# Placed query weights at the entry of the second attention layer, and projections moved between its scores

**Profiler page.** One profiled execution on the slowest core, in us unless ns is written; L12 is line 12 of the kernel. 1 busy time (PEld: TensorE's weight loads), 2 busy tenths in 40 slices (PEclk: granted clock), 3 DMA queues, 4 the chain that ended last, 5 costly groups with the idle time before them and its releaser, 6 DMA issues. The chain is left out here.

```text
span 561.0 us, 9958 instructions; the slowest of 8 cores (555.7 to 561.0 us)
## 1 busy us (share of the span) xinstructions
PE 515.0 (92%) x3536; PEld 343.8 (61%) x3536; DVE 381.6 (68%) x1011; ACT 303.3 (54%) x410; POOL 275.2 (49%) x154
## 2 busy tenths in 40 slices
PE   3799999978899999999999989989999999999893
PEld 1688788867567676665488977655454545454331
DVE  0654235435687878762689864888898998998655
ACT  1422221114665756664042233159999899899970
POOL 0311113003897989986122012429769659677411
PEclk9799999996999999999999999969999999999997
DMA  7942179610553535720685735942241340400000
GB/s 192 291 154 73 39 170 198 146 62 10 135 123 86 136 91 129 161 93 3 222 271 182 212 97 75 180 105 32 31 59 16 46 52 9 45 2 1 1 1 37
DMA packets 28158, 55.64 MB, mean 99 GB/s; under 512 B 5597, under 2 KB 17694, under 8 KB 26190
## 3 DMA queue, kind: packets, MB, share of 16 engines
q1 hardware_dynamic: 20190, 47.75, 36.3%
q10 hardware_dynamic: 7920, 7.26, 5.0%
HBM read 36.11 MB, written 7.02 MB: 77 GB/s over the span
## 5 line engine op out<-in xcount | busy, mean ns | idle before, releaser
L1616 DVE CUSTOM_DVE_ANT_0 tile_b<-l_psR,maskN 128x400 f32<-128x400 f32 (+1 forms) x256 | 132.7, 570 | 19.4 <-PE l_psR L1715 18.5
L1531 POOL TENSOR_TENSOR l_pt<-l_pt,l_maskT 128x1024 f32<-128x1024 f32 x50 | 118.0, 2397 | 53.1 <-ACT l_pt L1571 53.1
L835 DVE TENSOR_REDUCE l_acc<-l_psR 128x1 f32<-128x424 f32 (+1 forms) x160 | 87.3, 590 | 26.6 <-PE l_psR L943 26.4
L682 POOL TENSOR_TENSOR l_pair_sums<-l_pt 128x1024 f32<-128x1024 f32 x31 | 73.7, 2381 | 37.9 <-ACT l_pt L772 37.5
L772 ACT ACTIVATE l_pt<-l_psB 128x1024 f32<-128x1024 f32 x64 | 65.6, 1026 | 29.4 <-PE l_psO L982 15.0
L1715 PE MATMUL l_psR<-split_w,qst 64*128 64x400 f32 (+1 forms) x256 | 74.7, 422 | 5.3 <-DVE l_acc L1616 2.7
L1586 ACT ACTIVATE l_pt<-l_pt 128x1024 f32<-128x1024 f32 (+1 forms) x73 | 75.6, 1063 | 1.2 <-POOL l_pt L1531 0.3
L1715 PEld LDWEIGHTS l_psR<-split_w,qst 64*128 64x128 f32 x256 | 38.5, 188 | 58.4 <-DVE l_acc L1616 48.1
L673 POOL TENSOR_TENSOR l_tok<-hT,l_tok 128x1024 fp32r<-128x1024 f32 (+1 forms) x9 | 18.3, 2030 | 86.2 <-ACT l_tok L748 86.2
L943 PE MATMUL l_psR<-l_kst,l_qst 128*128 128x424 f32 (+1 forms) x160 | 53.7, 392 | 6.3 <-issue 3.3
L1768 PE MATMUL l_psO<-l_pt,V 128*32 128x512 f32 (+1 forms) x416 | 58.7, 604 | 0.1
(11 more groups left out here) (157 smaller groups left out, 802.5 us busy)
## 6 DMA issues: line engine op xcount, KB each, us to landing
l_kst<-l_later_keys SPq DMA_DIRECT2D x36, 264.1 KB, 4.6
mid_w<-in_w SPq DMA_DIRECT2D x32, 256.0 KB, 3.6
l_later_keys<-tile_c ACTq DMA_DIRECT2D x24, 256.0 KB, 5.1
split_w<-proj SPq DMA_DIRECT2D x48, 100.1 KB, 3.8
l_kst<-proj SPq DMA_DIRECT2D x12, 264.1 KB, 4.7
l_qst<-proj SPq DMA_DIRECT2D x64, 32.0 KB, 2.5
maskN<-in_maskN SPq DMA_DIRECT2D x2, 800.5 KB, 8.6
hT<-in_ctxT SPq DMA_DIRECT2D x2, 800.0 KB, 17.5
```

Of the source, the lines that this page charges most:

```text
L682: pool.tensor_tensor(pair_sums[:, i, :], pt[:, (full - 1) % NPT0, :], pt[:, full % NPT0, :], ALU.add).then_inc(s_pairs, 1)
L835: dve.tensor_reduce(acc[:, h % 2, qt, c:c + 1], psR[:, ring[at] % NR, 0:w], AX.X, ALU.max).then_inc(s_red, 1)
L1531: pool.tensor_tensor(probabilities(n, r), probabilities(n, r), mask_of(t, r), ALU.add).then_inc(s_padd, 1)
L1616: dve.tensor_tensor_reduce(junk[:, n % 2, 0:hi - lo], bank(at)[:, 0:hi - lo], maskN[:, qt % QT, lo:hi], 1.0, -3e38, ALU.add, ALU.max, acc[ ...
```

**Old kernel.**

- median of 3 runs: 564.53 us (562.94 to 578.36)
- profiled execution: 562.79 us, span 561.0 us
- PE busy: 515.0 us (92%)
- VectorE (DVE) busy: 381.6 us (68%)
- ScalarE (ACT) busy: 303.3 us (54%)
- GpSimd (POOL) busy: 275.2 us (49%)
- mean granted TensorE clock, core 6: 0.970

**Reference program.**

```python
# layer 0, its end
out = rmsnorm(attn_out, postnorm_w)
out = gelu(out @ mlp_w1 + mlp_b1) @ mlp_w2 + mlp_b2
x = out + residual
...
# layer 1
q = x @ Wq + bq
k = ctx @ Wk + bk
v = ctx @ Wv + bv
q = q.reshape(b, l, KVH, GROUPS, HD).transpose(0, 2, 3, 1, 4)
k = k.reshape(b, s, KVH, HD).transpose(0, 2, 1, 3)
v = v.reshape(b, s, KVH, HD).transpose(0, 2, 1, 3)
scores = einsum('bkgld,bksd->bkgls', q, k) * scale + mask
attn = softmax(scores, axis=-1)
out = einsum('bkgls,bksd->bkgld', attn, v) @ Wo + bo
...
```

**Change tried.**

- The weights of query groups 0 and 1 are also laid out by the host so that one product puts the queries of the first key head into the rows of their stack (`wqp`, `bqp`). ScalarE writes the stack's first slot from there, and VectorE subtracts in the rows of the low part. No DMA copy stands between projection and score for that head.
- All four query groups are projected in full in the ramp; before, two were projected in the middle block and two in the ramp.
- Of the 13 value tiles, four are early as before, one stands ahead of the transposes of `x1` and one behind them, and seven are in the ramp; before, five stood behind the queries and four in the ramp. What is left of the ramp when the first "B" is reached is put ahead of it.
- The keys of the first head are copied to their stack right behind the issue of the last MLP weight; for that the stack slot lies elsewhere (`key_slot`) and `w2s` has a tile of its own.
- The stack's zeros and ones are set by GpSimd: one key slot at the start of the middle block, the rest in layer 1. ScalarE's rounding of `maskP` comes after the second query group.

```diff
-EARLY_V, RAMP_V = 4, 4
-RAMP_Q = (2, 3)
+EARLY_V, GAP_V = 4, 2
+RAMP_V = T1 - EARLY_V - GAP_V
...
 def with_ramp(plan):
-    work = [("v", t) for t in range(T1 - RAMP_V, T1)]
-    for i, g in enumerate(RAMP_Q):
-        work[3 * i:3 * i] = [("q", g, 0), ("q", g, 1)]
+    q = [[("q", g, half) for half in range(2)] for g in range(KO)]
+    v = [("v", t) for t in range(T1 - RAMP_V, T1)]
+    work = q[0] + q[1] + v[:2] + q[2] + v[2:4] + q[3] + v[4:]
     out = []
     for item in plan:
+        if item[0] == "B":
+            out += work
+            work = []
         out.append(item)
         if item[0] == "A" and sum(x[0] == "A" for x in out) % 3 == 0 and work:
             out.append(work.pop(0))
...
# middle, SyncE
+            if f == NW:
+                sp.dma_start(wqp[:, :, :, :], ios["wqp"]).then_inc(s_wqp, 16)
...
+        sp.wait_ge(s_ones, 1)
+        sp.wait_ge(s_split, 4 - EARLY_J)
+        copy_keys(sp, kst, k1, 0, s_k1)
         for q in range(QT):
             sp.dma_start(keep["maskN"][:, q, :], ios["maskN"][q]).then_inc(s_mn1, 16)
...
-        sp.wait_ge(s_ones, 1)
-        sp.wait_ge(s_split, 4 - EARLY_J)
-        copy_keys(sp, kst, k1, 0, s_k1)
-        sp.wait_ge(s_zeros, 1)
-        sp.wait_ge(s_split, kq[("Q", 1)])
-        copy_queries(sp, qst, q1, 0, s_stack, (0,))
...
# middle, ScalarE
-                m = kq[item]
-                if m > 2:
-                    act.wait_ge(s_split, m - 2)
                 act.wait_ge(s_pre, 1)
-                for out in (q1[:, i, 0, :], val[:, m % 2, 0:L]):
-                    mm = act.activation(out, src[:, 0:L], ACT.Identity, bias=bqs[:, i:i + 1], scale=D1 ** -0.5)
-                mm.then_inc(s_sfree, 1)
+                act.wait_ge(s_split, 4 - EARLY_J)
+                act.activation(qst[:, 0, i * L:i * L + L], src[:, 0:L], ACT.Identity, bias=bqs[:, KO + i:KO + i + 1], scale=D1 ** -0.5)
+                act.activation(val[:, i, 0:L], src[:, 0:L], ACT.Identity, bias=bqs[:, KO + i:KO + i + 1], scale=D1 ** -0.5)\
+                   .then_inc(s_placed_hi, 1)
...
# middle, VectorE
-        dve.memset(qst[:, :, :].bitcast(F32), 0.0).then_inc(s_zeros, 1)
-        for t in range(EARLY_V, T1 - RAMP_V):
+        for t in range(EARLY_V, EARLY_V + GAP_V):
             values(t)
+        for j in range(2):
+            dve.wait_ge(s_placed_hi, j + 1)
+            for lo in (32, 96):
+                part = qst[lo:lo + 32, 0, j * L:j * L + L]
+                dve.tensor_tensor(part, val[lo:lo + 32, j, 0:L], part.bitcast(F32), ALU.subtract).then_inc(s_placed, 1)
...
# middle, TensorE
         down(NF - 1)
+        for t in range(EARLY_V, EARLY_V + GAP_V // 2):
+            value(t)
...
+        for t in range(EARLY_V + GAP_V // 2, EARLY_V + GAP_V):
+            value(t)
         pe.wait_ge(s_sfree, na[("XT", QT - 1)])
-        pe.wait_ge(s_wq1, 16)
-        for g in range(KO - len(RAMP_Q)):
-            dst = bank_s(("Q", g))
+        pe.wait_ge(s_wqp, 16)
+        for j in range(2):
+            dst = bank_s(("Q", j))
             for ko in range(KO):
-                mm = pe.matmul(dst[:, 0:L], wq1[:, ko, g * P:(g + 1) * P], x1T[:, ko, :], start=(ko == 0), stop=(ko == KO - 1))
+                mm = pe.matmul(dst[:, 0:L], wqp[:, j * 2 + ko // 2, ko % 2, :], x1T[:, ko, :], start=(ko == 0), stop=(ko == KO - 1))
             mm.then_inc(s_s, 1)
-        for t in range(EARLY_V, T1 - RAMP_V):
-            value(t)
...
+def key_slot(kv):
+    return (kv + 2) % KSLOTS
...
# layer 1, SyncE: masks first, then the stacks
-        copy_queries(sp, qst, q1, 1, s_stack)
-        sp.wait_ge(s_ones, KSLOTS)
-        copy_keys(sp, kst, k1, 1, s_k)
         sp.dma_start(placed, ios["place"]).then_inc(s_place_in, 16)
...
-        copy_queries(sp, qst, q1, 2, s_stack)
+        sp.wait_ge(s_ones, 2)
+        copy_keys(sp, kst, k1, 1, s_k)
+        sp.wait_ge(s_zeros, 1)
+        sp.wait_ge(s_q, 2)
+        copy_queries(sp, qst, q1, 1, s_stack)
+        sp.wait_ge(s_ones, KSLOTS)
         copy_keys(sp, kst, k1, 2, s_k)
-        for p in range(3, SLOTS):
+        for p in range(2, SLOTS):
             copy_queries(sp, qst, q1, p, s_stack)
```

More of the change, by code:

```diff
@@ L103 @@
 CONST_AT, CONSTS = {}, 0
-for name, w in (("ident", P), ("sel", 128), ("b1", NF), ("bq1", KO), ("bk1", 1), ("bq0", KO), ("bk0", KO), ("tcol", 4)):
+for name, w in (("ident", P), ("sel", 128), ("b1", NF), ("bq1", KO), ("bk1", 1), ("bqp", 2), ("bq0", KO), ("bk0", KO), ("tcol", 4)):
     CONST_AT[name] = (CONSTS, w)
     CONSTS += w
-L1_SEMAPHORES = ["wo_in", "maskN_in", "bc_in", "stack_ones", "stack_zeros", "m_full", "a_full", "a_reduced",
+L1_SEMAPHORES = ["wo_in", "maskN_in", "bc_in", "stack_ones", "stack_zeros", "placed_hi", "placed_queries", "m_full", "a_full", "a_reduced",
                  "nmax", "max_hi", "max_hilo", "b_full", "masked", "exp", "pv", "maskP_bounded", "maskP_hi",
@@ L1034, in middle @@
     w1, w2 = sb("w1", [P, NW, D]), sb("w2", [P, NW, D])
-    split_w = keep["split_w"][:, 0:8 * D].rearrange("p (w a c n) -> p w a c n", w=2, a=2, c=2)
-    w1s, w2s = split_w[:, 0], split_w[:, 1]
+    w1s = keep["split_w"][:, 0:4 * D].rearrange("p (a c n) -> p a c n", a=2, c=2)
+    w2s = sb("w2s", [P, 2, 2, D], F32R)
+    wqp = keep["tile_b"][:, 2:4, :].rearrange("p a (j k n) -> p (a j) k n", j=2, k=2)
     xo, yn = sb("xo", [P, QT, D]), sb("yn", [P, QT, D])
@@ L1043, in middle @@
     kst, qst = key_stacks(keep["split_w"]), keep["qst"]
-    s_ones, s_zeros = sem("l1_stack_ones"), sem("l1_stack_zeros")
+    s_ones, s_placed_hi, s_placed = sem("l1_stack_ones"), sem("l1_placed_hi"), sem("l1_placed_queries")
+    s_wqp = sem("mid_placed_weights_in")
     hb = sb("hb", [P, 2, L])
@@ L1066, in middle @@
     for_act = [("J", c) for c in range(EARLY_J, 4)] + [("T", q) for q in range(QT)] + [("H", f) for f in range(NF)] \
-        + [("XT", q) for q in range(QT)] + [("Q", g) for g in range(KO) if g not in RAMP_Q]
+        + [("XT", q) for q in range(QT)] + [("Q", j) for j in range(2)]
     for_dve = [("O", q) for q in range(QT)] + [("V", t) for t in range(T1 - RAMP_V)]
@@ L1070, in middle @@
     nv = {x: i + 1 for i, x in enumerate(for_dve)}
-    kq = {x: i + 1 for i, x in enumerate([x for x in for_act if x[0] in "JQ"])}
     block = ctx.enter_context(nc.Block())
@@ L1104, in _ @@
         pool.memset(V1[:, :, :, D1:2 * D1], 1.0).then_inc(s_one, 1)
+        pool.memset(kst[:, key_slot(0), :].bitcast(F32), 1.0).then_inc(s_ones, 1)
         pool.memset(mhalf[:, :], -0.5).then_inc(s_half, 1)
@@ L1108, in _ @@
         pool.tensor_tensor(rs[:, :], rs[:, :], mhalf[:, :], ALU.pow).then_inc(s_rs, 1)
+        for n, c in enumerate(range(EARLY_J, 4)):
+            lo, hi = PR0[c], PR0[c + 1]
+            pool.wait_ge(s_sfree, na[("J", c)])
+            pool.tensor_tensor(k1[:, 1, lo:hi], val[:, n % 2, 0:hi - lo], k1[:, 0, lo:hi].bitcast(F32), ALU.subtract).then_inc(s_split, 1)
         for raw in raw_masks(keep)[0:len(PE_KT) - RAW_LATE]:
@@ L1111, in _ @@
             pool.tensor_scalar(raw, raw, LOWEST, None, ALU.max).then_inc(s_low, 1)
[L1112 to L1127, removed]
     @block.scalar
@@ L1138, in _ @@
                 lo, hi = PR0[i], PR0[i + 1]
-                for out in (k1[:, 0, lo:hi], val[:, kq[item] % 2, 0:hi - lo]):
+                for out in (k1[:, 0, lo:hi], val[:, (i - EARLY_J) % 2, 0:hi - lo]):
                     mm = act.activation(out, src[:, 0:hi - lo], ACT.Identity, bias=bk[:, 0:1])
@@ L1162, in _ @@
                                ACT.Copy).then_inc(s_sfree, 1)
-        act.wait_ge(s_zeros, 1)
-        act.wait_ge(s_split, kq[("Q", 1)])
-        copy_queries(act, qst, q1, 0, s_stack, (1,))
     @block.vector
     def _(dve):
-        dve.tensor_scalar(bqs[:, :], bq[:, :], D1 ** -0.5, None, ALU.mult).then_inc(s_pre, 1)
+        dve.tensor_scalar(bqs[:, 0:KO], bq[:, :], D1 ** -0.5, None, ALU.mult)
+        dve.tensor_scalar(bqs[:, KO:KO + 2], keep["bqp"][:, :], D1 ** -0.5, None, ALU.mult).then_inc(s_pre, 1)
         dve.wait_ge(s_x, 16)
@@ L1353, in copy_keys @@
         for half in (0, 64):
-            sp.dma_start(kst[half + row:half + row + 16, kv % KSLOTS, 0:N1].bitcast(F32),
+            sp.dma_start(kst[half + row:half + row + 16, key_slot(kv), 0:N1].bitcast(F32),
                          k1[16 * kv:16 * kv + 16, part, :].bitcast(F32)).then_inc(s_k[kv % KSLOTS], 16)
@@ L1419, in layer1_attention @@
     s_place_in, s_place = sem("l1_place_in"), sem("l1_place")
+    s_wq1 = sem("mid_wq1_in")
+    s_zeros, s_placed_hi, s_placed = sem("l1_stack_zeros"), sem("l1_placed_hi"), sem("l1_placed_queries")
     s_copy, s_padd, s_zero = sem("l1_copied"), sem("l1_masked_by_pool"), sem("l1_zeros")
@@ L1493, in _ @@
         sp.dma_start(wo[:, :, :], ios["wo1"]).then_inc(s_wo, 16)
-        sp.wait_ge(s_q, len(RAMP_Q))
+        sp.wait_ge(s_q, KO)
         for p in range(KV1 - KSLOTS):
@@ L1508, in _, with queries_low @@
         pool.memset(mz[:, :, :, :].bitcast(F32), 0.0).then_inc(s_zero, 1)
```

(47 more changed lines are left out.)

**Outcome.** Run time stayed within half a per cent, up by 0.40%.

The changed kernel took 568.05 us in the median of 14 runs, against 564.92 us for the kernel before in 14 runs. The ratio of the two is 1.0040, 95% interval [1.0022, 1.0059]: about 2.3 us slower, outside its own uncertainty and well within 2%. (The plain medians also hold some executions of a slower state, in which the cores of a die show a lower granted clock; the ratios leave those out.) The profiled execution took 565.48 us, with a span of 563.7 us on core 0.

What follows compares the result with a forecast made beforehand. It took TensorE's work and waits at layer 1's entry and ramp as the bound: 8.3 - 5 - 2.6 = +0.7 us, less 2 to 3 us from the clock, stated as net -2 us. Forecast 562.0 us, range 558.5 to 566.5.

Steps and rivals of the forecast that it cites:

- The entry: Entry of layer 1: without the DMA copy and three value tiles, the first score comes 2.6 us earlier.
- What hides in the ramp: Ramp of layer 1: of 8.3 us of TensorE work added between scores, 5 us fills idle time.
- The clock: Thin stretch at the ramp's end: with TensorE kept full, clock stays at 1.00, giving back 2 to 3 us until 375.
- +0.7: First probability product of layer 1: net move in us, 8.3 added less 5 hidden less 2.6 from the entry.
- -2 to -3: Ramp's thin stretch until 375: microseconds given back by the granted clock staying at 1.00 instead of 0.50.
- The rival named in the prediction: Ramp of layer 1: no added work hides and the clock falls all the same, 570.2 us; no separate chance given.

**Why the prediction was wrong.**

It forecast 562.0 us, a gain of about 2 us, and the kernel became 0.4% slower, about 2.3 us.

- **The entry.** Forecast: the first score comes 2.6 us earlier, since the DMA copy and three value tiles leave the path. Measured: 8.72 us from the MLP's sum instead of 11.8 on the five cores of the kernel before whose clock was full there, 3.1 us. Right, a little small: what stands between query products and score took 2.24 us and not 2.5, and the two tiles pushed the queries back by less than 0.1 us and not 0.3. In the mean of the cores it is 3.7 us, as three cores before also had a short fall of the clock there, which the forecast did not count.
- **What hides in the ramp.** This step failed. Forecast: of 8.3 us of added projections 5 us fit into the idle time between scores, which leaves 3.3. The sum itself was short: four query halves at 1.13 us and three tiles at 1.4 make 8.7. Measured at full clock: from the first score to the first negated maximum 20.28 us instead of 19.76, on to the first probability product 8.80 instead of 4.09, in all 5.2 us longer. So about 3.5 us were hidden and not 5. The idle time was read as one pool of eight microseconds. It is two: before the last maximum, where a projection between scores does run beside VectorE, and behind it, where a serial chain runs (negated maxima, transposition, copy on ScalarE, first product). Four more pieces, three in the first part and one at the start of the second, cost 0.5 us of their 4.5. But the first of the three leftover tiles stands in TensorE's program behind a score that waits for that copy. So it starts when the chain ends, though TensorE stood idle for 1.11 us just before, and all three add their full length. Leaving those three out brought the stretch back to 4.09 us on every core and the kernel to 0.9964 of the time before. **This is the main cause of the outcome: three value tiles queued between the end of the maxima's chain and the first probability product, 4.7 us on every core.**
- **The clock.** Forecast: with TensorE kept full the granted clock stays at 1.00, which gives back 2 to 3 us. For the place that was meant it held mostly: the low clock that every core had somewhere between 359 and 376 us was gone on five of eight cores and short on three. The part behind the first probability product is 2.0 us shorter in the mean. This goes with the clock: before, this part took 193.0 and 193.2 us on the two cores whose clock was low for nine microseconds of it and 191.3 to 191.5 on the other six, low for 3 to 4.4 us; after, it was low on none, and all took 189.8 to 189.9.

  But the same change opened a gap of 2.25 us without work at the entry, where value tiles had stood, and the forecast put nothing for what it would do. That step failed too. The clock fell to 0.50 there on five of eight cores and made the stretch from the first score to the first negated maximum 22.64 us in the mean instead of 20.28. Matmuls into banks that nobody reads, put in that gap with nothing else changed, kept it at 1.00 on all cores, and the kernel took 1.0012 [0.9991, 1.0033] of the time before. This is the second cause, 2.4 us in the mean and up to 5.5 on a core. The Trainium skill, "TensorE: Matmul & The Clock Gate", section "Part 1: The HAM clock gate", describes a gate that passes half of the clock's pulses unless TensorE has recently been busy. The trace agrees, with 0.50 behind the gap and 1.00 once it is filled.
- **The sum.** In the mean of the cores: -3.7 (entry), +2.9 (first score to first negated maximum, 2.4 of it the clock), +5.3 (on to the first probability product, of it 0.6 a late fall of the clock on three cores), -2.0 (behind), together +2.5 us. By cost the tiles are the larger part. By error of the forecast the two are near each other: the ramp's work cost 5.2 us and not 3.3, and the clock's falls at the entry and in the ramp cost 3.0 us where nothing was put. The forecast's own terms, +0.7 and -2 to -3, also give 562.2 to 563.2 us beside the kernel before at 564.5, not 562.0. The rival named in the prediction, that none of the added work hides, was too dark: about 3.5 us did.

With three of the value tiles moved from the ramp into the entry's gap, both causes go at once: the clock held there on all eight cores, the stretch from the first negated maximum to the first probability product was 4.1 us, and the kernel took 0.992 [0.9904, 0.9937] of the time before, with all its work done. The idea of the placed queries was sound; where the displaced tiles were put lost its gain.

**What to carry to other kernels.**

Idle time of TensorE is worth only what stands ahead of the wait in its program: before counting a stretch as room for moved work, look which instruction it waits at there, and split the room at every serial chain. When work is taken off a path to shorten it, look at what TensorE does in the time that remains; here a gap of about two microseconds halved the clock for 3 to 14 us on five of eight cores, and the work that was taken away may be just what should fill it. Put leftovers of a ramp where the engine waits, not ahead of the first instruction that everything waits for.

**What the runs showed of the hardware.**

- A gap of 2.25 us on TensorE, the same on all cores, was followed by a granted clock of 0.50 on five of eight cores of the changed kernel and on all eight when three tiles were left out, and on none when it was 0.46 us long; with three value tiles in it (0.80 us left, 0.89 on one core) on none either. The fall was not the same from core to core: in the changed kernel it began from 0.1 us before the first score to 2.3 us behind its start and lasted from 3.4 microseconds to some 14.
- Shorter idle stretches close together were also followed by a fall. In the kernel before, TensorE was idle for 0.88 us, did 1.2 us of transposes and was idle for 0.69 us again; three of eight cores fell to 0.50 for 3.4 us. With a value tile in each of the two stretches none fell on the 40 cores of the five later profiles. No kernel changed only this.
- At 0.50 the whole ramp slowed and not only TensorE: half a query group's products went from 1.13 to 2.07 us, and VectorE, whose maxima wait for scores, was busy 2.71 of five microseconds on a core at 0.50 and 4.31 on one at 1.00.
